# An RWKV block: the scan's input kept in PSUM, the initial state copied by VectorE, and scan c ahead of product c+2

## The edit

The product of k and v is written back into the PSUM bank; the shift by one token moves to `v_hi` and `v_lo`, whose column 0 is set to zero once. VectorE copies the initial state (128 x 2) into column 0 of the bank, one copy for each chunk, and the scan reads the bank and writes SBUF. `s0_place` on GpSimd goes. The bank of chunk c is now free for chunk c+2 after scan c, so `spread_v` and `bonus_sum` wait for `scan_done`, and VectorE's order puts scan c ahead of `kv` c+2. TensorE's order is unchanged.

```diff
--- before.py
+++ after.py
@@ -228,8 +228,8 @@
         sq_ready, stdo_ready, std2_ready, xc_ready, relu_ready, kk_ready, thr_ready = (sem(n) for n in (
             "sq_ready", "stdo_ready", "std2_ready", "xc_ready", "relu_ready", "kk_ready", "thr_ready"))
 
-        xm_ready, s0_placed, p_ready, rk_ready, sx2_ready = (sem(n) for n in (
-            "xm_ready", "s0_placed", "p_ready", "rk_ready", "sx2_ready"))
+        xm_ready, p_ready, rk_ready, sx2_ready = (sem(n) for n in (
+            "xm_ready", "p_ready", "rk_ready", "sx2_ready"))
         vlo_ready, vhi_ready = sem("vlo_ready"), sem("vhi_ready")
 
         tr1_done, w1_done, w2_done, td1_done, td2_done, pk_done, pvv_done, pr_done, pg_done = (sem(n) for n in (
@@ -275,17 +275,6 @@
 
         @block.gpsimd
         def _(pool):
-            def s0_place(b):
-
-                if isinstance(b, int) and b == 0:
-                    pool.wait_ge(s0_in, 16 * HALVES)
-                else:
-                    pool.wait_ge(gather_done, 2 * b)
-                for a in range(HALVES):
-                    dst = rec[:, G * a:G * a + G, :, 0]
-                    src = s0[:, a, b, :].rearrange("p (q g) -> p g q", g=G)
-                    nc.gpsimd.tensor_copy(dst, src).then_inc(s0_placed, 1)
-
             def product(b, c):
 
                 if c == 0:
@@ -317,7 +306,8 @@
 
                 pool.wait_ge(vhi_ready, n + 1)
                 pool.wait_ge(v_ready, n + 1)
-                nc.gpsimd.tensor_tensor(v_lo[:], v_sb[:, n], v_hi[:].bitcast(F32), ALU.subtract).then_inc(vlo_ready, 1)
+                nc.gpsimd.tensor_tensor(v_lo[:, :, 1:L], v_sb[:, n, :, 0:L - 1], v_hi[:, :, 1:L].bitcast(F32),
+                                        ALU.subtract).then_inc(vlo_ready, 1)
 
             def lora_low(n, c):
 
@@ -351,6 +341,8 @@
             nc.gpsimd.memset(eps[:], EPS).then_inc(zeroed, 1)
             nc.gpsimd.memset(blank[:], 0.0).then_inc(zeroed, 1)
             nc.gpsimd.memset(decay[:, :, :, :, 0], 0.0).then_inc(zeroed, 1)
+            nc.gpsimd.memset(v_hi[:, :, 0:1].bitcast(F32), 0.0).then_inc(zeroed, 1)
+            nc.gpsimd.memset(v_lo[:, :, 0:1].bitcast(F32), 0.0).then_inc(zeroed, 1)
 
             split_low(0)
             split_low(1)
@@ -363,7 +355,6 @@
             mixed(0, 2)
             mixed(0, 3)
             mixed(0, 4)
-            s0_place(0)
             v_low(0)
             rk_product(0)
             product(0, 0)
@@ -385,7 +376,6 @@
             product(0, 7)
             v_low(1)
             with pool.Fori(1, B - 1) as i:
-                s0_place(i)
                 rk_product(i)
                 product(i, 0)
                 product(i, 1)
@@ -408,7 +398,6 @@
                 product(i, 7)
                 v_low(i + 1)
 
-            s0_place(B - 1)
             rk_product(B - 1)
             product(B - 1, 0)
             product(B - 1, 1)
@@ -469,7 +458,7 @@
                 act.wait_ge(pvv_done, n + 1)
                 if not isinstance(n, int) or n:
                     act.wait_ge(spread_done, CHUNKS * n)
-                nc.scalar.activation(v_hi[:], by2(pa[1]), ACT.Copy).then_inc(vhi_ready, 1)
+                nc.scalar.activation(v_hi[:, :, 1:L], by2(pa[1])[:, :, 0:L - 1], ACT.Copy).then_inc(vhi_ready, 1)
                 nc.scalar.activation(v_sb[:, n], by2(pa[1]), ACT.Copy).then_inc(v_ready, 1)
 
             def take_r(n):
@@ -547,7 +536,7 @@
                 nc.scalar.activation(std1[:, first:end], mv1[:, first:end, 1], ACT.Sqrt,
                                      bias=eps[:]).then_inc(std1_ready, 1)
 
-            act.wait_ge(zeroed, 3)
+            act.wait_ge(zeroed, 5)
             load_table(ACT.Sqrt)
             std_1(0, TILES)
             act.wait_ge(rstd1_ready, 2)
@@ -673,19 +662,22 @@
 
                 if c == 0:
                     dve.wait_ge(k_ready, b + 1)
-                    dve.wait_ge(s0_placed, 2 * b + 2)
+                    if isinstance(b, int) and b == 0:
+                        dve.wait_ge(s0_in, 16 * HALVES)
                 dve.wait_ge(spread_done, CHUNKS * b + c + 1)
+                first = s0[:, c // G, b, :].rearrange("p (q g) -> p q g", g=G)[:, :, c % G]
+                nc.vector.tensor_copy(by2(pv[c % 2])[:, :, 0], first).then_inc(a_ready, 1)
                 k_b = k_sb[:, b, c // G, 0:L - 1].unsqueeze(1).broadcast_to([P, Q, L - 1])
-                nc.vector.tensor_tensor(rec[:, c, :, 1:L], by2(pv[c % 2])[:, :, 0:L - 1], k_b,
-                                        ALU.mult).then_inc(a_ready, 1)
+                rows = by2(pv[c % 2])[:, :, 1:L]
+                nc.vector.tensor_tensor(rows, rows, k_b, ALU.mult).then_inc(a_ready, 1)
 
             def scan(b, c):
 
                 if c == 0:
                     dve.wait_ge(w_ready, 2 * b + 2)
-                dve.wait_ge(a_ready, CHUNKS * b + c + 1)
-                rows = rec[:, c].rearrange("p q t -> p (q t)")
-                nc.vector.tensor_tensor_scan(rows, decay[:, b, c // G].rearrange("p q t -> p (q t)"), rows, 0.0,
+                dve.wait_ge(a_ready, 2 * (CHUNKS * b + c + 1))
+                nc.vector.tensor_tensor_scan(rec[:, c].rearrange("p q t -> p (q t)"),
+                                             decay[:, b, c // G].rearrange("p q t -> p (q t)"), pv[c % 2][:], 0.0,
                                              ALU.mult, ALU.add).then_inc(scan_done, 1)
 
             def bonus_out(b):
@@ -830,8 +822,8 @@
             td_low(0)
             gate(0)
             kv(0, 0)
+            shift1(1, 0)
             scan(0, 0)
-            shift1(1, 0)
             shift1(1, 1)
             kv(0, 1)
             kv(0, 2)
@@ -841,11 +833,11 @@
             mix(1, 0)
             scan(0, 3)
             mix(1, 1)
+            kv(0, 4)
             mix(1, 2)
-            kv(0, 4)
+            scan(0, 4)
             kv(0, 5)
             mix(1, 3)
-            scan(0, 4)
             scan(0, 5)
             kv(0, 6)
             mix(1, 4)
@@ -858,38 +850,38 @@
             wkv_out(0)
             with dve.Fori(1, B - 1) as i:
                 kv(i, 0)
+                centre(i - 1)
                 scan(i, 0)
-                centre(i - 1)
                 shift1(i + 1, 0)
                 shift1(i + 1, 1)
                 kv(i, 1)
                 head_rstd(i - 1)
                 scan(i, 1)
                 kv(i, 2)
+                gated_norm(i - 1)
+                scan(i, 2)
                 kv(i, 3)
-                gated_norm(i - 1)
                 mix(i + 1, 0)
+                scan(i, 3)
+                kv(i, 4)
                 mix(i + 1, 1)
                 mix(i + 1, 2)
-                kv(i, 4)
-                scan(i, 2)
+                scan(i, 4)
                 residual(i - 1, 0)
                 residual(i - 1, 1)
                 moments(i - 1)
-                scan(i, 3)
+                kv(i, 5)
                 normalise2(i - 1)
                 mix(i + 1, 3)
-                kv(i, 5)
+                scan(i, 5)
                 kv(i, 6)
-                scan(i, 4)
                 mix2(i - 1, "ffn_maa_k", 0)
                 mix2(i - 1, "ffn_maa_k", 1)
+                scan(i, 6)
                 mix2(i - 1, "ffn_maa_r", 0)
                 mix(i + 1, 4)
                 mix2(i - 1, "ffn_maa_r", 1)
-                scan(i, 5)
                 kv(i, 7)
-                scan(i, 6)
                 scan(i, 7)
                 bonus_out(i)
                 gate(i + 1)
@@ -900,19 +892,19 @@
             kv(B - 1, 0)
             kv(B - 1, 1)
             scan(B - 1, 0)
-            kv(B - 1, 2)
             centre(B - 2)
             scan(B - 1, 1)
+            kv(B - 1, 2)
             kv(B - 1, 3)
             scan(B - 1, 2)
+            scan(B - 1, 3)
             kv(B - 1, 4)
             head_rstd(B - 2)
-            scan(B - 1, 3)
+            scan(B - 1, 4)
             kv(B - 1, 5)
-            scan(B - 1, 4)
             gated_norm(B - 2)
+            scan(B - 1, 5)
             kv(B - 1, 6)
-            scan(B - 1, 5)
             kv(B - 1, 7)
             scan(B - 1, 6)
             residual(B - 2, 0)
@@ -1049,7 +1041,7 @@
                     if not isinstance(b, int) or b:
                         pe.wait_ge(vr_ready, b)
                 elif c >= 2:
-                    pe.wait_ge(a_ready, CHUNKS * b + c - 1)
+                    pe.wait_ge(scan_done, CHUNKS * b + c - 1)
                 for part, v in enumerate((v_hi, v_lo)):
                     mm = nc.tensor.matmul(pv[c % 2][:], spread_r[:, c, :], v[:].rearrange("p q t -> p (q t)"),
                                           start=(part == 0), stop=(part == 1))
@@ -1068,7 +1060,7 @@
 
             def bonus_sum(b):
                 pe.wait_ge(rk_ready, b + 1)
-                pe.wait_ge(a_ready, CHUNKS * b + CHUNKS - 1)
+                pe.wait_ge(scan_done, CHUNKS * b + CHUNKS - 1)
                 for a in range(HALVES):
                     mm = nc.tensor.matmul(pv[0][:, 0:L], bonus[:, a].rearrange("p g h -> p (g h)"), rk[:, a, :],
```

## What the kernel has to compute

```python
w = jnp.exp(-jnp.exp(time_decay + jnp.tanh(xw @ td_w1) @ td_w2)).reshape(b, l, h, s_)
r, k, v = (xr @ Wr.T), (xk @ Wk.T), (xv @ Wv.T)          # each reshaped to (b, l, h, s_)
s0 = state[:, 2:2 + s_].reshape(b, h, s_, s_)
def step(s, rkvw):
    r_t, k_t, v_t, w_t = rkvw
    a = k_t[..., :, None] * v_t[..., None, :]
    out = jnp.einsum('bhi,bhij->bhj', r_t, u * a + s)
    s = a + w_t[..., :, None] * s
    return (s, out)
_, out = jax.lax.scan(step, s0, rkvw)
```

## Where the time went without the edit

| | |
|---|---|
| Time, median of 3 runs | 189.95 us (189.59 to 192.49) |
| Profiled execution, span | 188.9 us |
| TensorE busy | 148.9 us (79%), 724 matmuls |
| VectorE busy | 153.6 us (81%), 261 instructions |
| GpSimd busy | 107.9 us (57%), 99 instructions |
| ScalarE busy | 82.5 us (44%) |
| 32 scans (L688, VectorE) | 47.9 us, mean 1508 ns |
| 32 kv products (L679, VectorE) | 21.1 us, mean 672 ns |
| 32 multiplies by r (L295, GpSimd) | 47.3 us, mean 1487 ns |

### Profiler output for the unedited kernel

How to read it: one execution, slowest core, us unless ns; L and a number is a source line. 1 busy time by engine, 2 the same in 40 slices (tenths; PEclk the granted TensorE clock), 3 DMA queues, 4 the chain that set the end, 5 groups by cost and what they waited for, 6 DMA issues and landing times.

```text
span 188.9 us, 2389 instructions
## 1 busy us (share of the span) xinstructions
PE 148.9 (79%) x724; PEld 111.3 (59%) x724; DVE 153.6 (81%) x261; ACT 82.5 (44%) x159; POOL 107.9 (57%) x99
## 2 busy tenths in 40 slices
PE   7788973859777599869959899499784777599493
PEld 6466861657374388628827688278551744277382
DVE  2269839899983999999977999999879999748633
ACT  3685791501443770646533923636314000264530
POOL 1095725599899356676995169479965535400000
PEclk9969999988999999969996999969999558999789
DMA  4999000000000000000001000000010000000101
GB/s 129 359 337 331 4 3 2 0 0 0 2 0 0 3 2 0 0 0 0 3 2 54 0 0 0 0 0 0 0 57 0 0 3 0 0 0 0 56 0 56
DMA packets 6672, 6.63 MB, mean 35 GB/s; under 512 B 1540, under 2 KB 6404, under 8 KB 6664
## 3 DMA queue, kind: packets, MB, share of 16 engines
q1 hardware_dynamic: 6664, 6.53, 10.7%
HBM read 5.48 MB, written 1.05 MB: 35 GB/s over the span
## 4 chain that ended last, share of the span: by engine, by line
DVE 40%; POOL 18%; PE 14%; issue 14%; ACT 5%; DMA 4%; SPq 2%; DVEq 1%; POOLq 0%; ACTq 0%
DVE rec L688 13%; POOL rec L295 10%; DVE rec L679 6%; DVE xm L663 4%; DMA x_sb<-in_x 4%; PE pc L959 3%; DVE sx L640 2%; POOL xm L301 2%; PE pv L1054 2%; POOL sx L313 2%; POOL v_lo L320 2%; DVE x L726 1%; DVE on L716 1%; POOL lora_hl L325 1%; PE pa L1010 1%
## 5 line engine op out<-in xcount | busy, mean ns | idle before, releaser
L295 POOL TENSOR_TENSOR rec<-rec,r_sb 128x512 f32<-128x512 f32 x32 | 47.3, 1487 | 25.8 <-DVE rec L688 25.8
L688 DVE TENSOR_TENSOR_SCAN rec<-decay,rec 128x512 f32<-128x512 f32 x32 | 47.9, 1508 | 0.5 <-DVE rec L679 0.4
L301 POOL TENSOR_TENSOR xm<-xm,xa 128x512 f32<-128x512 f32 x20 | 28.0, 1419 | 9.3 <-DVE xm L663 9.3
L679 DVE TENSOR_TENSOR rec<-pv,k_sb 128x510 f32<-128x510 f32 x32 | 21.1, 672 | 4.0 <-PE pv L1054 4.0
L1054 PE MATMUL pv<-v_hi,spread_r 128*128 128x512 f32 x32 | 17.2, 539 | 3.9 <-DVE rec L679 3.0
L990 PE MATMUL pa<-xin,w_sb 128*128 128x256 f32 x48 | 14.6, 432 | 6.3 <-DVE xin L643 6.3
L663 DVE SCALAR_TENSOR_TENSOR xm<-pa,vec_sb,sx 128x256 f32<-128x256 f32 x40 | 16.8, 472 | 0.3 <-PE pa L1010 0.2
L990 PEld LDWEIGHTS pa<-xin,w_sb 128*128 128x128 f32 x48 | 9.3, 211 | 10.2 <-DVE xin L643 7.1
L1064 PE MATMUL py<-rec,early_sb 128*32 128x512 f32 x64 | 9.7, 681 | 6.5 <-POOL rec L295 6.4
L1010 PE MATMUL pa<-lora_hl,w_hi 128*128 128x256 f32 x40 | 12.0, 337 | 2.8 <-POOL lora_hl L325 2.3
L1054 PE MATMUL pv<-v_lo,spread_r 128*128 128x512 f32 x32 | 14.0, 437 | 0.0
(11 more groups left out here) (143 smaller groups left out, 352.8 us busy)
## 6 DMA issues: line engine op xcount, KB each, us to landing
x_sb<-in_x SPq DMA_DIRECT2D x1, 768.0 KB, 7.3
late_sb<-in_late SPq DMA_DIRECT2D x1, 768.0 KB, 6.8
out<-y_sb SPq DMA_DIRECT2D x3, 256.0 KB, 2.2
w_sb<-in_w SPq DMA_DIRECT2D x1, 640.0 KB, 4.8
w_sb<-in_w SPq DMA_DIRECT2D x1, 384.0 KB, 3.3
x_sb<-in_x SPq DMA_DIRECT2D x1, 256.0 KB, 2.7
td_sb<-in_td SPq DMA_DIRECT2D x2, 128.0 KB, 4.5
Wk_sb<-in_Wk SPq DMA_DIRECT2D x1, 256.0 KB, 5.6
```

The costliest lines, as they stand in the source:

```text
L295: nc.gpsimd.tensor_tensor(rec[:, c], rec[:, c], r_b, ALU.mult).then_inc(p_ready, 1)
L301: nc.gpsimd.tensor_tensor(xm[j][:], xm[j][:], xa[:, :, 1:L + 1], ALU.add).then_inc(xm_ready, 1)
L679: nc.vector.tensor_tensor(rec[:, c, :, 1:L], by2(pv[c % 2])[:, :, 0:L - 1], k_b, ALU.mult).then_inc(a_ready, 1)
L688: nc.vector.tensor_tensor_scan(rows, decay[:, b, c // G].rearrange("p q t -> p (q t)"), rows, 0.0, ALU.mult, ALU.add).then_inc(scan_done, 1)
```

## Timing with the edit

The kernel now needs 5.6% more time.

The changed kernel takes 203.17 us (median of 6 runs), the kernel before 190.39 us beside it. The ratio is 1.056, with a 95% interval of 1.049 to 1.063: 5.6% slower.

A forecast was written before the change was run, and what follows sets the result against it. VectorE was taken to set the pace. Per middle pass 3.7 + 2.3 + 0.9 - 3.0, less 0.4, gives 3.5 us, 7 for two; last batch 0, first batch gains 2: 190 + 7 - 2 = 195 us, range 187.5 to 200.

The forecast's parts named there:

- The relief: Scans reading PSUM stop contending with GpSimd multiplies: 3.0 us off the GpSimd tail per middle pass, 0.4 us for VectorE.
- The stalls inside a pass: Middle passes: gated norm waits 1.2 us, mixes 0 and 1 0.95 us each, behind spreads; 3.7 us per pass with hand-overs.
- the end of a pass: GpSimd tail of a middle pass: four multiplies fall from 6.97 to 5.1 us, the addition from 2.34 to 1.3.
- The last batch: Last batch: 3 us of scan relief against 1 us of copies and 2 us of stalls, net 0.
- The first batch: First batch, with the most collisions: a gain of about 2 us.
- VectorE's order by itself: Middle passes: scans 5 and 6 now precede mix 4, which releases the GpSimd tail; costs 2.3 us per pass.
- The copies: Middle passes: seven copies of the initial state on VectorE at 0.13 us, adding 0.9 us per pass.

## Afterwards

### Why the prediction was right in direction and too small

The change was forecast to cost 5 us (190 to 195 us, range 187.5 to 200) and costs 5.6%, about 10.7 us of 190.4; the median is 203.2 us. **The main cause is the late release of the PSUM banks in front of TensorE's unchanged order.** With the order and copies of the change but the product in SBUF, letting TensorE wait for the scan instead of the product raised the time from 1.054 to 1.108 of the kernel before, by 10.3 us; and in the changed kernel, moving the work that VectorE needs ahead of the waiting spreads and bonus sum lowered it from 1.056 to 1.007, by 9.3 us.

Counted from the kernel before, the new order with the copies into SBUF costs 5.4%, the late release another 5.4%, and moving product, state and the scan's input to PSUM gives 5.1% back.

- **The relief was forecast rightly.** The prediction said that scans which read their second operand from PSUM stop holding up GpSimd and being held up. They went from 1508 to 1205 ns on average and the multiplies by r from 1487 to 1282 ns. A part of the scans' gain is VectorE's order, since with that order alone they took 1398 ns. Putting the product and the state back into SBUF, all else as in the change, gave 1353 and 1452 ns and raised the ratio from 1.056 to 1.108, about 10 us, so this side is worth as much as the late release costs. About 5.5 us of those 10 are copies that would have waited in SBUF, as adding only the copies there to the kernel before suggests (1.029, interval 1.015 to 1.043). They aren't a gain over the kernel before, which has no such copies on VectorE. The Trainium skill, page "SBUF — State Buffer", section "Who interferes with whom", says that a VectorE instruction with two SBUF inputs contends with a GpSimd instruction that reads SBUF, and that in a two-port mode, which a plain copy can enter, whichever of the two issues first has the shared ports for its whole instruction and the other blocks. The traces agree: scans and multiplies got shorter when one scan input moved to PSUM, and a copy of 2 elements took 0.99 us into SBUF and ended 0.03 us after a GpSimd addition, and 0.155 us on average into PSUM. In which mode that copy ran, no trace shows.
- **The stalls inside a pass were forecast about right.** The prediction put 1.2 us ahead of the gated norm, 0.95 us each ahead of mixes 0 and 1, 3.7 us in all with hand-overs. The first middle pass shows 1.67, 0.64 and 1.52 us, the second 1.12, 0.64 and 1.51. Besides, the first has 0.59, 0.65, 0.63 and 0.24 us ahead of the centring, the residual, the second norm and the feed-forward mix: 5.9 us up to mix 4. With matmuls on an idle bank in two of TensorE's gaps, which kept the clock up there, the same stretch had only 3.3 us of waits, and the kernel was no faster. So this term is not what made the forecast too small.
- **The step that failed is the end of a pass.** The prediction let it end with GpSimd's multiplies after mix 4, and subtracted their 3.0 us of relief. GpSimd did get faster there, 4.94 us for four multiplies where it had 6.97. But the pass no longer ended with it: in the first pass these multiplies were over at 100.5 us, and the sum that closes the pass began at 107.6. The bonus sum uses the bank of chunk 6 and so waits for scan 6; TensorE idled 2.75 us ahead of it, and only then came the feed-forward product, the r product and the gate's product, 7.2 us at full clock from the bonus sum's start. VectorE had finished its scans and waited 6.9 and 3.9 us for the gate, where it had not waited before. With VectorE's new order alone, in the kernel before, the gate waited 1.9 us in each pass. That TensorE backlog was missing from the sum altogether: the second middle pass, at full clock in its last third, took 45.1 us, 5.7 more than the 39.4 before, where 3.5 was forecast. Moving the bonus sum behind the feed-forward and r products, and two other groups ahead of spreads, brought the passes to 40.4 and 40.5 us. The Trainium skill, page "PSUM — Partial Sum Buffer", section "Engine vs sequencer instructions", says that matmuls start and complete in program order. The traces agree: none of the next 28 matmul rows (two for each f32 matmul of the program) started while the bonus sum waited, though the input of the first 8 had been ready for 1.2 us.
- **The last batch was forecast as even and was not.** From its first kv to the end of scan 7 it took 23.4 us where it had taken 20.9. The forecast set 3 us of scan relief against 1 us of copies and 2 of stalls. The relief came, 9.5 us for eight scans where they had taken 12.9, but the stalls were under-sized: VectorE waited 5.1 us, 2.3 of them ahead of the gated norm, and before not at all. Part of that may be the granted clock, 0.65 there and 0.75 before. The first batch gained 1.5 us where 2 were forecast.
- **VectorE's order by itself** costs 1.8%, 3.5 us for the whole kernel, as the kernel before with only that order showed. The forecast had 2.3 us per pass for scans 5 and 6 ahead of mix 4; the passes grew by 2.8 and 1.5 us.
- **The copies cost less than forecast.** The prediction counted seven per pass at 0.13 us, 0.9 us; there are eight. Each takes 0.155 us, but the product behind it starts 0.04 to 0.07 us after the copy does (0.15 for the first), 0.5 us in all.
- **The clock widened the loss in the profiled execution, and its share elsewhere is not isolated.** After gaps of 2.2 and 2.1 us ahead of spreads, the stretch from 76 to 82 us of the first pass had a granted clock of 0.50, which is 1.2 GHz. So had the same part of the second pass. The first pass had it again from 94 to 97 us, after the gap ahead of the bonus sum, and took 4.0 us more than the second; 2.9 of them lie between the bonus sum's start and the end of the gate's product (10.1 us against 7.2). Matmuls on an idle bank in the gaps ahead of spreads kept the output projection at 1.89 us instead of 3.53, and the time stayed the same (1.058 against 1.056), but the clock then fell behind the bonus sum in both passes, and the gate waited 5.6 us. Set against the 3.9 us at full clock, that makes 1.7 us per pass, an estimate from these two waits, for the clock at the end of a pass. This fall followed the wait for scan 6, so it belongs to the late release too.

What stays open: how much of the 9.3 us from TensorE's new order a kernel with the early release would also gain, since that was not run, and how the time would change with the clock kept up at the end of a pass. No run tried the last batch with another order on TensorE.

### What to carry to other kernels

When a buffer comes free later, don't price only the product that refills it: list everything that the in-order engine has queued behind the new wait, up to the next instruction that another engine needs, and follow it to the end of the pass. A change that moves a release and leaves the waiting engine's order as it was is half a change; here the order was worth 9.3 us and the release cost 10.3. Even with both halves the kernel was level with the one before (ratio 1.007), and the new order on VectorE has a price of its own, 3.5 us in the kernel before. Relief from contention is real money, but it counts only where the relieved engine still ends the stage.

### What the runs showed of the hardware that was not expected

A copy of two elements per partition was among the things that GpSimd holds up: 155 ns on average into PSUM, 473 to 548 ns into SBUF, up to 1.16 us for one of them, and 5.5 us for the kernel when 32 were added (ratio 1.029, 1.015 to 1.043). The product of PSUM by SBUF was not held up by writing back to PSUM: 686 ns against 672 ns into SBUF. The scan of 512 elements took 1205 ns on average with its second input in PSUM, hardly above the 1.16 us that it takes beside an idle GpSimd with both in SBUF.
